# Routing steps moved ahead of the experts, and the last layer norm's roots moved to GpSimd

## What was changed

In the routing, part of the choice moves into block 0, counting into block 1, the search of the first half of the keys ahead of block 2, the weights one chunk earlier, and the two rank matmuls from between TensorE's up and down products to behind its second chunk. In the last layer norm the moments of a lot are taken one pair a chunk, each waiting for its own gathers only; GpSimd computes the roots of all lots with its power operation, the first three among the gathers, the others behind them; VectorE's Newton steps are gone; ScalarE norms three groups of a lot beside the block and the rest behind it.

```diff
+            def roots(lot):
+                m = JB * len(FINISH[LOTS[lot]])
+                nstat_, nv_, nr_, na_, nb_ = (row[lot % 2] for row in (nstat, nv, nr, na, nb))
+                pool.wait_ge(pool_moments_ready, lot + 1)
+                t.add(pool.tensor_scalar(nv_[:, 0:m], nstat_[:, 0:m, 2], 1.0 / D, LN_EPS, ALU.mult, ALU.add))
+                t.add(pool.tensor_scalar(na_[:, 0:m], nstat_[:, 0:m, 1], -1.0, 1.0, ALU.mult, ALU.mult))
+                t.wait()
+                t.add(pool.tensor_tensor(nr_[:, 0:m], nv_[:, 0:m], neg_half[:, 0:m], ALU.pow))
+                t.wait()
+                pool.tensor_tensor(nb_[:, 0:m], na_[:, 0:m], nr_[:, 0:m], ALU.mult).then_inc(pool_lot_ready, 1)
...
-                for n in order:
+                for i, n in enumerate(order):
+                    if k == K - 1 and i in ROOTS_AT:
+                        roots(ROOTS_AT.index(i))
                     gather(k, n)
+            upto_lot = [JB * sum(len(FINISH[i]) for i in LOTS[:n + 1]) for n in range(len(LOTS))]
+            ROOTS_AT = [upto_lot[1], upto_lot[1] + 5, upto_lot[3]]
...
+            for lot in range(len(ROOTS_AT), len(LOTS)):
+                roots(lot)
...
@@ scalar
+            BESIDE = 3
-                for a, n in groups[part * len(groups) // parts:(part + 1) * len(groups) // parts]:
+                for a, n in groups[part:part + 1] if part < BESIDE else groups[part:]:
...
-                ffn_block(r + SA + i, beside=None if lot is None else lambda c: norm_groups(lot, c, NC - 1))
+                ffn_block(r + SA + i, beside=None if lot is None else
+                          lambda c: norm_groups(lot, c - 1) if 1 <= c <= BESIDE else None)
                 if lot is not None:
+                    norm_groups(lot, BESIDE)
                     store(lot)
...
@@ tensor
-            ffn_block(SH, 1, TL, early_slot(1), between=ranks)
+            ffn_block(SH, 1, TL, early_slot(1), beside=lambda c: ranks() if c == 1 else None)
...
@@ vector
-                choose(EARLY_CHOSEN, NT)
+                choose(EARLY_TILES, NT)
...
+                    elif g == 0 and c == 2:
+                        choose(EARLY_CHOSEN, EARLY_TILES)
-                    elif g == 1 and c == 1:
+                    elif g == 1 and c == 0:
                         shift()
-                    elif g == 1 and c in (2, 3):
-                        low_half(4, c - 2)
-                    elif g == 2 and c < 2:
-                        largest_keys(c * NT // 2, (c + 1) * NT // 2)
-                        if c == 1:
-                            places()
-                    elif g == 2 and c == 2:
+                    elif g == 1 and c in (1, 2):
+                        low_half(4, c - 1)
+                    elif g == 1 and c == 3:
+                        count()
+                    elif g == 2 and c == 0:
+                        largest_keys(NT // 2, NT)
+                        places()
+                    elif g == 2 and c == 1:
                         weigh()
...
             ffn_block(1, TL, beside=routed_beside(1))
-            count()
             place_keys()
+            largest_keys(0, NT // 2)
             add_shared(1, ahead_tiles(1))
...
-                if lot and LOTS.index(i - 1) != POOL_LOT:
-                    inverse(LOTS.index(i - 1), lot)
+                def moments_beside(part):
+                    gathered(ORDER.index(lot[part]))
+                    if part == 0:
+                        counted(dve, down_read, g + 1)
+                    ins = moments(LOTS.index(i - 1), lot, part, 1)
+                    if part < len(lot) - 1:
+                        return
+                    ins.then_inc(pool_moments_ready, 1)
+                ffn_block(g, beside=(lambda c: moments_beside(c - 1) if 1 <= c <= len(lot) else None) if lot else None)
```

More of the change, by code:

```diff
@@ L271, in build @@
         rows_gathered = [sem(f"rows_gathered{q}") for q in range(GS)]
-        lot_ready = sem("lot_ready")
-        norm_steps = sem("norm_steps")
         groups_normed = sem("groups_normed")
@@ L416, in build @@
         LOTS = [i for i in range(S2) if FINISH[i]]
-        POOL_LOT = len(LOTS) - 2
         ORDER = []
@@ L758, in gather @@
                 turn[0] += 1
+            t = Tally(pool, pool_lot_steps)
+            def roots(lot):
+                m = JB * len(FINISH[LOTS[lot]])
+                nstat_, nv_, nr_, na_, nb_ = (row[lot % 2] for row in (nstat, nv, nr, na, nb))
+                assert m <= 2 * JT
+                pool.wait_ge(pool_moments_ready, lot + 1)
[5 more added lines that the diff above has]
+                pool.tensor_tensor(nb_[:, 0:m], na_[:, 0:m], nr_[:, 0:m], ALU.mult).then_inc(pool_lot_ready, 1)
             def combine(k):
@@ L947, in _, with norm_groups @@
             stored = [0]
[L949 to L954, removed]
+            BESIDE = 3
+            def norm_groups(lot, part):
+                if part == 0:
+                    act.wait_ge(pool_lot_ready, lot + 1)
                 groups = list(enumerate(q * JB + j for q in FINISH[LOTS[lot]] for j in range(JB)))
@@ L977, in _ @@
                 lot = LOTS.index(i - 2) if i - 2 in LOTS else None
-                ffn_block(r + SA + i, beside=None if lot is None else lambda c: norm_groups(lot, c, NC - 1))
+                ffn_block(r + SA + i, beside=None if lot is None else
+                          lambda c: norm_groups(lot, c - 1) if 1 <= c <= BESIDE else None)
                 if lot is not None:
+                    norm_groups(lot, BESIDE)
                     store(lot)
             for lot in [n for n, i in enumerate(LOTS) if i >= S2 - 2]:
-                norm_groups(lot, 0, 1)
+                for part in range(BESIDE + 1):
+                    norm_groups(lot, part)
                 store(lot)
@@ L1592, in _, with moments @@
             r = blocks_until(dve, E - 1)
-            t = Tally(dve, norm_steps)
-            def moments(lot, pairs):
-                if lot > 1:
+            def moments(lot, pairs, part=0, parts=2 * JT):
+                if part == 0 and lot > 1:
                     dve.wait_ge(groups_normed, JB * sum(len(FINISH[i]) for i in LOTS[:lot - 1]))
-                for n, q in enumerate(pairs):
+                for n, q in list(enumerate(pairs))[part:part + parts]:
                     ins = dve.bn_stats(pair_stats(nstat[lot % 2], n), two_groups(y[:, q * JB:(q + 1) * JB, :]))
                 return ins
[L1605 to L1625, removed]
             def last_groups(lot, pairs):
@@ L1630, in last_groups @@
                 m = len(groups)
-                dve.wait_ge(pool_lot_ready, 2)
+                dve.wait_ge(pool_lot_ready, len(LOTS))
                 for j in range(m // 2, m):
```

## The program it belongs to

```python
x = layernorm(x + ssm_layer(x))                 # sigmoid decays, a scan over time, norm
gate = x @ Wg.T + routing_bias                  # [tokens, 8]
top_idx = top_k(gate, 4)
weights = softmax(where(chosen, gate, -inf))
out = swiglu(x, Ws1, Ws2, Ws3)                  # shared expert, H = 682
eo[e] = swiglu(x, W1[e], W2[e], W3[e])
x = layernorm(x + out + sum_e eo[e] * weights[:, e])
```

## Baseline

| what | value |
|---|---|
| time, median of 3 | 1002.87 us |
| the profiled execution | 1002.12 us, its span 1000.3 us |
| TensorE matmul busy | 975.2 us (97%) |
| VectorE, ScalarE, GpSimd busy | 562.6, 509.3, 545.3 us |
| granted TensorE clock, mean | 0.999 |
| TensorE busy from 100 to 140 us | 37.39 of 40 us |
| TensorE busy from 180 to 200 us | 18.26 of 20 us |
| TensorE busy from 910 to 950 us | 40.00 of 40 us |
| TensorE busy from 950 to 990 us | 34.63 of 40 us |
| TensorE busy from 990 us to the end | 3.70 of 10.3 us |

### Profiler output for the unedited kernel

The page is one execution under the profiler, slowest core; times in us unless marked ns, Lnnn a source line. Parts: engine busy times, 40 slices in busy tenths (PEclk is TensorE's granted clock), DMA queues, the critical chain, the costliest instruction groups (busy, mean ns, idle before and its releaser), DMA issues.

```text
span 1000.3 us, 25270 instructions
## 1 busy us (share of the span) xinstructions
PE 975.2 (97%) x8054; PEld 798.4 (80%) x8054; DVE 562.6 (56%) x1411; ACT 509.3 (51%) x1250; POOL 545.3 (55%) x513
## 2 busy tenths in 40 slices
PE   9998999999999999999999999999999999999986
PEld 4665666688887888888788878788888887888865
DVE  4998687745544455554545545444454554445776
ACT  3776354355454554554445545444554554544556
POOL 4554027758633238624864025086898860885881
PEclk9999999999999999999999999999999999999999
DMA  6959024364442333353334214229864881895683
GB/s 228 247 139 179 1 60 131 92 180 130 154 118 77 104 90 97 97 170 99 101 96 143 48 48 132 54 53 195 116 96 81 127 120 44 124 133 83 96 163 109
DMA packets 168050, 113.85 MB, mean 114 GB/s; under 512 B 113596, under 2 KB 160191, under 8 KB 166848
## 3 DMA queue, kind: packets, MB, share of 16 engines
q0 software_dynamic: 29808, 58.37, 27.9%
q1 hardware_dynamic: 115888, 33.15, 15.8%
q10 hardware_dynamic: 22304, 21.76, 6.4%
HBM read 47.09 MB, written 43.12 MB: 90 GB/s over the span
## 4 chain that ended last, share of the span: by engine, by line
PE 79%; POOL 6%; DVE 6%; issue 3%; DMA 3%; ACT 1%; SPq 1%; ACTq 0%; DVEq 0%; POOLq 0%
PE psA L1063 49%; PE psB L1094 19%; PE psA L1011 5%; POOL y_sum L754 3%; POOL rows_by_place L690 2%; DMA rows_by_place<-y_rows,place 2%; PE psB L1097 2%; DVE g_lo L1495 1%; PE psC L1045 1%; PE psA L1094 1%; SPq L516 1%; DVE g_hi L1495 1%; DVE psC L1485 1%; PE psB L1024 1%; DMA y_sum<-rows_by_place,place 1%
## 5 line engine op out<-in xcount | busy, mean ns | idle before, releaser
L869 ACT ACTIVATE sil<-psA 128x256 f32<-128x256 f32 (+1 forms) x456 | 178.8, 399 | 287.3 <-PE psA L1063 266.9
L1485 DVE SCALAR_TENSOR_TENSOR g<-psA,sil 128x256 f32<-128x256 f32 (+1 forms) x160 | 71.9, 450 | 307.0 <-ACT sil L869 306.5
L754 POOL DMA_INDIRECT y_sum<-rows_by_place,place x128 | 200.1, 1563 | 81.3 <-issue 37.7
L1063 PE MATMUL psA<-xb_odd,work 128*128 128x256 f16 x1980 | 221.1, 273 | 0.3 <-issue 0.2
L1063 PEld LDWEIGHTS psA<-xb_odd,work 128*128 128x128 f16 x1980 | 193.3, 98 | 23.7 <-issue 1.3
L1094 PE MATMUL psB<-work,g_hi 128*128 128x256 f16 x1260 | 211.4, 273 | 0.2
L1063 PE MATMUL psA<-xb,work 128*128 128x256 f16 x1782 | 199.0, 273 | 3.9 <-DMA row_weights<-rows_by_place 1.7
L1063 PEld LDWEIGHTS psA<-xb,work 128*128 128x128 f16 x1782 | 173.6, 98 | 26.1 <-issue 6.2
L1485 DVE SCALAR_TENSOR_TENSOR psC<-psA,sil 128x256 f32<-128x256 f32 (+3 forms) x296 | 133.1, 449 | 82.7 <-ACT sil L869 77.8
L1094 PE MATMUL psB<-work,g_lo 128*128 128x256 f16 x630 | 171.7, 273 | 0.0
L701 POOL DMA_INDIRECT rows_by_place<-y_rows,place x96 | 94.9, 988 | 136.6 <-DMA rows_by_place<-y_rows,place 121.8
(11 more groups left out here) (176 smaller groups left out, 1031.9 us busy)
## 6 DMA issues: line engine op xcount, KB each, us to landing
stage<-wpack POOLq DMA_DIRECT2D x9, 2176.0 KB, 9.0
rows_by_place<-eb ACTq DMA_DIRECT2D x57, 256.0 KB
work<-xT SPq DMA_DIRECT2D x7, 512.0 KB, 5.7
work<-half_beta SPq DMA_DIRECT2D x6, 512.0 KB, 4.7
work<-x_tok POOLq DMA_DIRECT2D x6, 512.0 KB, 6.9
rows_by_place<-eb ACTq DMA_DIRECT2D x6, 384.0 KB
rows_by_place<-zeros SPq DMA_DIRECT2D x1, 2112.0 KB, 13.1
rows_by_place<-y_rows,place POOLq DMA_INDIRECT x128, 2.5
```

The source lines that it names most:

```text
L754: pool.indirect_dma_start(out=y_sum[:, n, :], out_offset=None, in_=xs, in_offset=bass.IndirectOffsetOnAxis(ap=place[:, k, n:n + 1], axis=0 ...
L869: act.activation(sil[r0:r0 + n, c % SLOTS, 0:T], psA[0:n, chunk_bank(c, T), 0:T], ACT.Silu, scale=1.0 / (XS * WS)).then_inc(silu_ready, 1)
L1063: last = pe.matmul(dst, W[:, ws, k, ci, :], xb[slot][:, KD * xs_ + k, 0:T], start=(k == 0 and n == 0), stop=(k == KD - 1 and n == 2))
L1485: dve.scalar_tensor_tensor(gated_rows(g, c, 0, n, T), src, 1.0 / (XS * WS), sil[r0:r0 + n, c % SLOTS, 0:T], ALU.mult, ALU.mult).then_inc(g ...
```

## A guess before measuring

TensorE was taken to bound the kernel nearly everywhere, idle for only 25 us; 1002.9 less 3 us (head) and 2 us (tail) gave 997.9, predicted as 998.0 us, range 994.0 to 1002.0.

## On the chip

About level: a run takes 0.45% less time than it did.

The kernel after took 998.21 us (median of 17 runs, 995.95 to 1003.54) against 1002.87 us before (17 runs beside them); the ratio is 0.9955, with a 95% interval of 0.9943 to 0.9967. That is 4.5 us less, give or take 1.2 us. The profiled execution took 997.64 us, with a span of 995.9 us, 4.4 us under the span before.

The account below looks back on a forecast made before the run.

Parts of the forecast that it names:

- 3 us from the routing: Routing stage, about 110 to 200 us: moved choice, earlier counting and weights take 3 us off TensorE's waits.
- 2 us from the tail: Late blocks after 950 us: moments by pair and no VectorE roots win up to 5 us, ScalarE's wait returns some 3.
- The fear that the scatters would eat part of the gain: Routing stage: part of the 4.3 us wait stays because the scatters still set when the first expert can start.
- the 4.3 us: Routing stage: TensorE's waits, 2.6 us for VectorE's late sums and 1.7 us for the first expert's rows.
- the size of a root on GpSimd: Tail: a root takes 1.6 us, so three among the gathers push the last gather's end from 977.2 to about 982.1.
- VectorE's 2.72 us wait for gathers: Late blocks: VectorE's wait before one lot's four moment instructions; asking one pair per chunk lets most of it go.
- ScalarE waits for the fourth lot's root: Last block: that root comes at 983.7 us, ScalarE waits before its third silu, giving back some 3 us.
- VectorE's lag: Late blocks: no more roots on VectorE shortens its lag; together with moments by pair up to 5 us.
- The strongest way to the slower side: Last three blocks: an early root holds all later gathers, head gives only 1 us, time 1008 us; slower 0.08.

## Looking back

### Why the prediction was right in its time and wrong in a step

The prediction was 998.0 us and the measured time 998.21 us. It came out of 3 us from the routing and 2 us from the tail. The first was right; the second was not there.

- **The main cause of the gain is the routing.** Predicted: 3 us, by taking 20 match-replace instructions out of the gap between two shared blocks and by an earlier start of the scatters. Measured: TensorE reaches the first expert block at 195.43 us instead of 198.36, 2.93 us earlier, and its 1.7 us wait for the first expert's rows is gone. With and without the new routing, in three pairs of kernels that are else the same, the ratios differ by 4.1 us (GpSimd's roots in both), 2.9 us (VectorE's roots in both) and 1.8 us (the old tail in both), each with an interval of 2 to 3 us to either side, 2.9 us in the mean. With the choice alone moved (the 20 match-replace instructions) the first expert block came 1.88 us earlier, about two thirds of the 2.93 us, and the kernel took 1.4 us less, with an interval from 2.9 us less to nothing.
- **The fear that the scatters would eat part of the gain** did not come true: the first scatter started at 138.8 us instead of 142.4, and the first rows were asked for at 190.4 us instead of 196.3. The prediction left 1.3 of the 4.3 us standing because of the scatters. What stayed was another wait: TensorE still waits 1.26 us for VectorE's sums in the third shared block, where it waited 0.94 us before.
- **The tail's gain of 2 us was wrong.** Measured: the stretch from the first late block to the end took 88.72 us before and 88.76 us after, and with the new tail put alone on the old kernel the time was 1002.56 us, a ratio of 0.9996 (0.9982 to 1.0011). The roots did push the gathers back, as predicted. The term that failed is the size of a root on GpSimd. It was taken as 1.6 us, from the root of a lot of 2 groups. The power operation takes 0.71 us on 2 columns, 1.35 us on 6 and 1.68 us on 8, and with its three small neighbours a root costs the gathers 2.2 to 2.5 us. Three made 7.1 us instead of 4.9 us, and the last gather ended 67.3 us after the first instead of 60.4.
- **Where it is paid was wrong as well.** Predicted: most of VectorE's 2.72 us wait for gathers goes, and ScalarE waits for the fourth lot's root in the last block. Measured: VectorE's wait for gathers grew to 3.8 us in the fifth block (the 22nd gather, counted from the first, starts 4.9 us later), and ScalarE waited 1.54 us in the sixth, for the third root; for the fourth it didn't wait at all. With the first four roots back on VectorE and all else as changed, the fifth block shrank from 15.62 to 12.03 us, the sixth from 12.93 to 11.09, and the kernel took 994.03 us, a ratio of 0.9919. That shows that the roots on GpSimd give back 3.6 us (by the two ratios, 0.9955 and 0.9919, give or take 2.7 us) that the rest of the change has won.
- **VectorE's lag was the wrong reason for a gain.** Predicted: its 13 small steps for the root of each lot hold TensorE. The fourth late block did shrink, from 12.07 to 10.70 us, but it takes 10.70 us with those steps back on VectorE as well. All kernels with the new tail share ScalarE's later norms (three groups beside the block, the rest behind it), which may be the reason; that part was not tried alone. The moments by pair are not needed for it: taken in one piece they leave the block at 10.70 us.
- **The moments by pair** win nothing beside those roots: with all pairs of a lot taken in one piece the kernel took 997.99 us. The fifth block grew to 17.17 us and the sixth shrank to 11.39, since both kernels wait for the third root, which ends at 972.1 us in both.
- **What filled the missing 2 us.** Routing 2.9 us and tail 0 leave 1.6 us of the measured 4.5. In the two profiled executions 1.5 us lie among the experts (713.22 and 711.71 us), where no instruction changed. The six other kernels, whose experts are the same too, took 711.9 to 717.5 us for that stretch in their profiled executions. The traces show where this spread lies: when the stretch is cut into groups of 30 matmuls, and each group is compared with the quickest of the eight kernels at the same place, the groups that lose over 0.25 us lose 3.3 us before and 1.7 us after, and each of them stands beside or just behind a subtraction on VectorE that was stretched to over 0.6 us (last section). The prediction had no term for this. So the agreement of 998.0 with 998.21 is partly luck, and whether the change makes these stretched subtractions rarer, or one execution differs from the next in them, was not settled.

The strongest way to the slower side, a root that waits for its moments and holds all later gathers, did not happen. GpSimd went from the gather ahead of each of the three roots to its first instruction in 0.1 us: the moments were always there.

### What to carry to other kernels

Work that leaves a busy engine is only saved if the engine that takes it has nothing of its own on the path. Before the change VectorE's 13 steps took 2.6 us (955.48 to 958.07) and a wait of 2.7 us for GpSimd's gathers came behind them in the same block, so they cost nothing there; on GpSimd the same roots stood in front of those gathers. Cost a moved operation at its own width, not from the nearest row of it at another width. And look at the stretch up to a common milestone, as here the first expert block and the first late block, since in a total of 1000 us that spreads by several us a tail that won nothing is easily hidden.

### What the runs showed of the hardware that I had not expected

**One subtraction on VectorE stretches when its operands all lie in SBUF and GpSimd computes beside it.** Rows of the subtraction in the kernel before, and the second of them in the kernel with the routing alone, with the least, median and longest duration in ns:

```profile
L1495 DVE TENSOR_TENSOR g_lo<-psC,g_hi x222: 406/415/559, 141.3 to 992.0; 128x256 f16<-128x256 f32 x94, 128x384 f16<-128x384 f32 x17
L1495 DVE TENSOR_TENSOR g_lo<-g,g_hi x158: 406/425/1960, 100.9 to 990.2; 128x256 f16<-128x256 f32 x128, 128x384 f16<-128x384 f32 x30
```

```profile
L1495 DVE TENSOR_TENSOR g_lo<-g,g_hi x158: 403/426/2673, 100.8 to 990.8; 128x256 f16<-128x256 f32 x128, 128x384 f16<-128x384 f32 x30
```

With one operand in PSUM (psC) it never takes over 0.56 us; with both in SBUF its median is nearly the same, but single ones take up to 2.67 us. In the kernel before, one of them ran from 238.04 for 1.61 us while GpSimd worked on two operands of its own in SBUF:

```profile
237.82 1.54 POOL L617 TENSOR_TENSOR work<-stage,work 128x704 f16<-128x704 f32 x1
...
238.04 1.61 DVE L1495 TENSOR_TENSOR g_lo<-g,g_hi 128x256 f16<-128x256 f32 x1
```

It ended 0.29 us behind GpSimd's operation. The block that held it took 11.63 us (230.46 to 242.09) instead of 10.70. In all eight traces 157 subtractions with both operands in SBUF took over 0.6 us, and every one of them overlaps an arithmetic operation of GpSimd; the 1025 that overlap none took 0.56 us at most, among them 587 beside a gather, a scatter or another DMA issue of GpSimd. And the 331 with an operand in PSUM that overlap such an operation took 0.55 us at most. The Trainium skill's page "GPSIMD Engine Reference", section "2. Architecture", says that GpSimd's physical read and write port to SBUF are shared with VectorE; the rows agree with it, as far as a coincidence in time can show it. These meetings are where the experts' stretch differs from kernel to kernel. Of its 1672 groups of 30 matmuls in the eight traces, 57 took over 0.25 us longer than the quickest kernel at the same place, 31.9 us in all; 53 of them, with 29.4 us, had a stretched subtraction that ended while they ran or at most 4 us ahead, which is so for only some 17% of all groups. No kernel was run without such meetings, so this too is a coincidence in time.

**The granted clock fell in the tail after, and not before.** Stretches of 5 us of the kernel after (PE and PEld busy, DVE, ACT, POOL, then the granted clock):

```profile
955.00:960.00 5.00, 4.44 (x40) 3.48 (x37) 2.69 (x7) 2.87 (x8) 4.39 (x3) 1.00 0.78 127
960.00:965.00 5.00, 2.41 (x12) 1.73 (x13) 2.72 (x6) 1.91 (x5) 4.09 (x4) 0.67 0.72 98
965.00:970.00 5.00, 5.00 (x32) 3.79 (x31) 1.18 (x3) 0.94 (x3) 4.24 (x5) 0.65 0.88 215
970.00:975.00 5.00, 5.00 (x49) 4.48 (x47) 3.25 (x8) 3.46 (x11) 4.35 (x5) 1.00 0.40 55
```

Around TensorE's wait of 2.83 us the granted clock was 0.67 and then 0.65 in the mean, between its two levels of 1.2 and 2.4 GHz, and the 66 matmuls that followed took 8.82 us instead of 7.37, so 1.45 us more behind the wait. In the kernel before, whose longest wait there was 2.05 us, the clock stayed at 1.00 from 950 to 990 us. In the kernel with moments in one piece TensorE waited longer, 5.01 us, and the clock fell there too, but it was back sooner:

```profile
960.00:965.00 5.00, 2.55 (x13) 1.80 (x14) 3.30 (x9) 2.18 (x6) 4.09 (x4) 0.67 0.76 103
965.00:970.00 5.00, 5.00 (x47) 4.47 (x46) 2.67 (x7) 2.78 (x7) 4.24 (x5) 0.99 0.70 130
```

There the 66 matmuls, from 967.24 us, ran in 7.37 us, and the seventh block still started at 978.63 us, against 978.48. So the slow matmuls aren't part of what the tail lost against before: the third root on GpSimd sets that start.
